# Expert steps rotated by five steps against the attention pass, with the gathered rows combined on GpSimd

**Trace summary.** One profiled execution on the slowest core, in us unless ns is written; L12 is line 12 of the kernel. 1 busy time (PEld: TensorE's weight loads), 2 busy tenths in 40 slices (PEclk: granted clock), 3 DMA queues, 4 the chain that ended last, 5 costly groups with the idle time before them and its releaser, 6 DMA issues. The chain is left out here.

```text
span 4489.4 us, 82707 instructions
## 1 busy us (share of the span) xinstructions
PE 3215.3 (72%) x21496; PEld 2736.2 (61%) x21496; DVE 3180.4 (71%) x9361; ACT 2106.5 (47%) x6246; POOL 846.7 (19%) x1104
## 2 busy tenths in 40 slices
PE   1399999654876868678686867778686866868553
PEld 0278887653765666657575766667576765757431
DVE  5377778353016878777877778787787878887898
ACT  3265457120554645546364554636364554636211
POOL 7211111011223031111203121111303111110100
PEclk9899999775988879788888888888888978888655
DMA  2733323641743434334334333334343433433000
GB/s 88 322 107 115 108 91 108 203 147 49 230 141 127 126 108 133 108 110 128 109 120 128 116 115 122 116 107 124 119 127 107 126 108 118 126 105 102 13 3 3
DMA packets 295817, 523.23 MB, mean 117 GB/s; under 512 B 33051, under 2 KB 170671, under 8 KB 291311
## 3 DMA queue, kind: packets, MB, share of 16 engines
q1 hardware_dynamic: 204463, 410.45, 29.0%
q0 software_dynamic: 21056, 71.35, 4.6%
q10 hardware_dynamic: 69888, 36.72, 2.8%
HBM read 398.84 MB, written 119.54 MB: 115 GB/s over the span
## 5 line engine op out<-in xcount | busy, mean ns | idle before, releaser
L1931 DVE MATCH_REPLACE8 tow_work<-tow_best,tow_work 128x256 f32<-128x256 f32 (+1 forms) x1856 | 984.3, 538 | 0.0
L1925 DVE MAX8 tow_best<-tow_work 128x8 f32<-128x256 f32 (+1 forms) x1856 | 929.6, 542 | 37.5 <-issue 37.5
L1658 ACT ACTIVATE tow_hid<-tow_ps_h,tow_wr 128x128 f32<-128x128 f32 x1984 | 547.9, 379 | 292.2 <-PE tow_ps_h L1362 291.1
L1362 PE MATMUL tow_ps_h<-tow_xs_t,tow_wr 128*128 128x128 f32 x3968 | 624.9, 322 | 27.2 <-ACT tow_xs_t L1631 12.9
L1362 PEld LDWEIGHTS tow_ps_h<-tow_xs_t,tow_wr 128*128 128x128 f32 x3968 | 583.8, 232 | 76.1 <-issue 44.3
L1381 PE MATMUL tow_ps_y<-tow_wr,tow_hid 128*128 128x128 f32 x3968 | 541.5, 291 | 0.0
L1381 PEld LDWEIGHTS tow_ps_y<-tow_wr,tow_hid 128*128 128x128 f32 x3968 | 514.1, 206 | 15.6 <-issue 15.3
L1273 POOL DMA_INDIRECT tow_yg<-scr_xs,tow_pos_g x256 | 252.0, 984 | 663.3 <-DMA scr_xs<-tow_ys 588.6
L1492 PE MATMUL tow_ps_x<-ident,tow_chosen 128*128 128x128 f32 x640 | 123.3, 314 | 242.4 <-DVE tow_chosen L1947 213.1
L1758 ACT COPY tow_ch_t<-tow_ps_x 128x512 f32<-128x512 f32 (+1 forms) x192 | 99.8, 520 | 396.6 <-PE tow_ps_x L1492 393.2
L1260 POOL DMA_INDIRECT scr_xs<-tow_xr,tow_pos_s x256 | 255.1, 996 | 102.2 <-issue 76.8
(11 more groups left out here) (241 smaller groups left out, 6521.1 us busy)
## 6 DMA issues: line engine op xcount, KB each, us to landing
tow_wr<-in_wr SPq DMA_DIRECT2D x496, 514.0 KB, 4.4
att_rel_v<-in_pv SPq DMA_DIRECT2D x128, 256.0 KB, 3.0
scr_xs<-att_zeros POOLq DMA_DIRECT2D x16, 1984.0 KB, 42.7
tow_xs<-scr_xs SPq DMA_DIRECT2D x240, 128.0 KB, 4.8
scr_xs<-tow_ys ACTq DMA_DIRECT2D x240, 128.0 KB, 1.9
att_xg<-scr_xt SPq DMA_DIRECT2D x64, 256.0 KB, 2.7
scr_o<-att_o_t SPq DMA_DIRECT2D x16, 1024.0 KB, 4.9
mix_og<-scr_o SPq DMA_DIRECT2D x16, 1024.0 KB, 6.7
```

The lines of the kernel that those rows point to most:

```text
L1362: last = mm(ps_h[n % 2][:, col(c)], wr[:, s % WB, j, col(c)], xs_t[:, s % 2, col(j)], start=True, stop=True)
L1658: last = nc.scalar.activation(hid[:, s % 2, c, j * P:(j + 1) * P], ps_h[n % 2][:, c * P:(c + 1) * P], ACT.Gelu, bias=wr[:, s % WB, j, 2 * ...
L1925: nc.vector.max(best[:, b, :], src[b]).then_inc(sm["found"], 1)
L1931: nc.vector.match_replace(work[:, b, 0:width], best[:, b, :], src[b], GONE).then_inc(sm["cleared"], 1)
```

**Starting point.**

| what | value |
|---|---|
| median of 3 runs | 4491.02 us |
| profiled execution, its own time | 4491.56 us |
| span of its trace | 4489.4 us |
| PE busy (matmul) | 3215.3 us, 72% |
| PEld busy (weight load) | 2736.2 us, 61% |
| DVE (VectorE) busy | 3180.4 us, 71% |
| ACT (ScalarE) busy | 2106.5 us, 47% |
| POOL (GpSimd) busy | 846.7 us, 19% |

**Computes.**

```python
h = _L0_tok_ref(x, ...)
h = h + _L0_attn_ref(_layernorm(h), ...)
h = h + _L0_ffn_ref(_layernorm(h), ...)     # 16 experts, top 4 of each token, 2 shared experts
h = h + _L1_attn_ref(_layernorm(h), ...)    # 8 heads of 16, SiLU, layer norm on q and k
h = h + _L1_ffn_ref(_layernorm(h), ...)     # top 64 of 512, top 128 of 256, top 64 of 512

# _L0_ffn_ref, the routed part
top_v, top_i = jax.lax.top_k(gate_probs, TOP_K)
top_v = jax.nn.softmax(top_v, axis=-1)
combine = jnp.einsum('tk,tke->te', top_v, jax.nn.one_hot(top_i, E, dtype=x.dtype))
for e in range(E):
    routed = routed + combine[:, e:e + 1] * _mlp(x, re_w1[e], re_b1[e], re_w2[e], re_b2[e])
```

**Modification.** The experts' steps are rotated against the steps of attention and patterns: steps 0 to 13 of a pass do expert steps 5 to 18 of group k, and steps 14 to 18 do expert steps 0 to 4 of group k+1. A shortened pass with five expert steps runs first. The shared experts are added at step 14, and the attention's statistics move to step 18. The gathered rows are multiplied by their weights in one GpSimd operation and summed in three more, in place of 16 operations on VectorE. The tables of top-k rounds and the attention's stages move one or two steps earlier. The store of a group's output is issued at step 8 instead of step 1, and the load of router rows at step 13 instead of 11.

```diff
--- before.py
+++ after.py
@@ -1150,15 +1150,22 @@
 
 
 
-        R0 = {17: (0, 1), 18: (1, 2)}
-        R1 = {0: (2, 5), 1: (5, 8), 2: (8, 10), 3: (10, 13), 4: (13, 16)}
-        R2 = {5: (0, 5), 6: (5, 9), 7: (9, 14), 8: (14, 18), 9: (18, 23), 10: (23, 28), 11: (28, 32)}
-        R3 = {12: (0, 2), 13: (2, 5), 14: (5, 7), 15: (7, 10), 16: (10, 13), 17: (13, 16)}
-        S2 = {3: (0, 1), 5: (2, 3)}
-        SE = {7: (0, 1), 9: (2, 3)}
-        S3 = {11: (0, 1), 13: (2, 3)}
-        S4 = {16: (0, 1), 18: (2, 3)}
-        IN, QKV, TURN, SC, OUT, FIN, S1 = 2, 3, 5, 6, 12, 14, 15
+        R0 = {16: (0, 1), 17: (1, 4), 18: (4, 5)}
+        R1 = {0: (5, 8), 1: (8, 11), 2: (11, 13), 3: (13, 16)}
+        R2 = {4: (0, 5), 5: (5, 9), 6: (9, 13), 7: (13, 17), 8: (17, 21), 9: (21, 26), 10: (26, 32)}
+        R3 = {11: (0, 3), 12: (3, 5), 13: (5, 8), 14: (8, 11), 15: (11, 14), 16: (14, 16)}
+        S2 = {2: (0, 1), 5: (2, 3)}
+        SE = {6: (0, 1), 9: (2, 3)}
+        S3 = {10: (0, 1), 12: (2, 3)}
+        S4 = {15: (0, 1), 18: (2, 3)}
+        IN, QKV, TURN, SC, OUT, FIN, S1 = 1, 2, 4, 5, 11, 13, 14
+        FIRST = 14
+
+        def expert_step(k, more, s):
+
+            if s < FIRST:
+                return k, s + S + 1 - FIRST
+            return (0 if k is None else k + 1) if more else None, s - FIRST
 
         @block.sync
         def _(sp):
@@ -1204,15 +1211,15 @@
             def one_pass(k, f, more_rows, more):
 
                 for s in range(S + 1):
-                    if s == 1 and f is not None:
-                        store(f)
                     if s == 2:
                         shared_rows(k)
+                    if s == 8 and f is not None:
+                        store(f)
                     if s + 1 < RS and s + 1 >= WB:
                         weights(k, s + 1)
                     if XB <= s + 3 < RS:
                         rows(k, s + 3)
-                    if s == 11 and more_rows:
+                    if s == 13 and more_rows:
                         router_rows(k + 2)
                     if more and s >= S + 1 - WB:
                         weights(k + 1, s - (S + 1 - WB))
@@ -1263,7 +1270,7 @@
 
             def gather(k):
 
-                pool.wait_ge(sm["combined"], ONE + k * TOPK)
+                pool.wait_ge(sm["combined"], ONE + k * 4)
                 src = pos[:, k * QT:(k + 1) * QT, :] if isinstance(k, int) else pos[:, ds(k * QT, QT), :]
                 nc.gpsimd.tensor_copy(pos_g[:, :], src.rearrange("p t q -> p (t q)")).then_inc(sm["pos_copied"], 1)
                 wait_apart(pool, cst, sm["pos_copied"], (2 * k + 2 if not isinstance(k, int) or k < G - 2 else G + k) + 1)
@@ -1275,8 +1282,28 @@
                         in_offset=bass.IndirectOffsetOnAxis(ap=pos_g[:, n:n + 1], axis=0),
                     ).then_inc(gathered, 16)
 
+            def combine(k):
+
+                at = ds(k * QT, QT)
+                every = yg[:, :, :].rearrange("p (t q) n -> p t q n", t=QT)
+                pool.wait_ge(gathered, k * (16 * N) + 16 * N)
+                nc.gpsimd.tensor_tensor(yg[:, :, :], yg[:, :, :],
+                                        wk[:, at, :].rearrange("p t q -> p (t q)").unsqueeze(2).broadcast_to([P, N, P]),
+                                        ALU.mult).then_inc(sm["combined"], 1)
+                wait_apart(pool, cst, sm["combined"], k * 4 + 1)
+                nc.gpsimd.tensor_tensor(every[:, :, 0:2, :], every[:, :, 0:2, :], every[:, :, 2:4, :],
+                                        ALU.add).then_inc(sm["combined"], 1)
+                wait_apart(pool, cst, sm["combined"], k * 4 + 2)
+                nc.gpsimd.tensor_tensor(every[:, :, 0, :], every[:, :, 0, :], every[:, :, 1, :],
+                                        ALU.add).then_inc(sm["combined"], 1)
+                wait_apart(pool, cst, sm["combined"], k * 4 + 3)
+                pool.wait_ge(sm["moe_done"], ONE + k + 1)
+                nc.gpsimd.tensor_tensor(h1[:, at, :], h1[:, at, :], every[:, :, 0, :],
+                                        ALU.add).then_inc(sm["combined"], 1)
+
             def one_pass(j, more):
                 gather(j)
+                combine(j)
                 norms_first(j)
                 if more:
                     scatter(j + 2)
@@ -1561,14 +1588,15 @@
                 if s in S4:
                     outputs(f, S4[s][1])
 
-            def one_pass(k, a, f):
-
-                if k is not None:
-                    turn_rows(k, 0)
-                    turn_rows(k, 1)
-                for s in range(S + 1):
-                    if k is not None and s < S:
-                        hidden(k, s)
+            def one_pass(k, a, f, more, begin=0):
+
+                for s in range(begin, S + 1):
+                    ke, e = expert_step(k, more, s)
+                    if ke is not None and e == 0:
+                        turn_rows(ke, 0)
+                        turn_rows(ke, 1)
+                    if ke is not None and e < S:
+                        hidden(ke, e)
                     if a is not None:
                         for u in range(8):
                             if s == SC + 2 + u // 2:
@@ -1583,17 +1611,17 @@
                             input_acts(a, (0, 1))
                     if f is not None:
                         patterns_first(f, s)
-                    if k is not None and s:
-                        expert_out(k, s - 1, 0)
+                    if ke is not None and e:
+                        expert_out(ke, e - 1, 0)
                     if f is not None:
                         patterns_middle(f, a, s)
                     if a is not None:
                         if s == S1:
                             input_acts(a, (2, 3))
-                    if k is not None and s:
-                        expert_out(k, s - 1, 1)
-                    if k is not None and s + 2 < RS:
-                        turn_rows(k, s + 2)
+                    if ke is not None and e:
+                        expert_out(ke, e - 1, 1)
+                    if ke is not None and e + 2 < RS:
+                        turn_rows(ke, e + 2)
                     if f is not None:
                         patterns_last(f, a, s)
                     if a is not None:
@@ -1613,13 +1641,15 @@
 
             pe.wait_ge(keep["w_in"], 16 * keep["w_loads"])
             pe.wait_ge(sm["c_half"], ONE + 1)
-            one_pass(0, None, None)
+            one_pass(None, None, None, True, FIRST)
+            one_pass(0, None, None, True)
             pe.wait_ge(sm["c_in"], ONE + 16 * 11)
-            one_pass(1, 0, None)
-            with pe.Fori(2, G) as k:
-                one_pass(k, k - 1, k - 2)
-            one_pass(None, G - 1, G - 2)
-            one_pass(None, None, G - 1)
+            one_pass(1, 0, None, True)
+            with pe.Fori(2, G - 1) as k:
+                one_pass(k, k - 1, k - 2, True)
+            one_pass(G - 1, G - 2, G - 3, False)
+            one_pass(None, G - 1, G - 2, False)
+            one_pass(None, None, G - 1, False)
 
         @block.scalar
         def _(act):
@@ -1792,18 +1822,20 @@
                 for t in S4.get(s, ()):
                     turn_chosen(2, t, N_OUT)
 
-            def one_pass(k, a, f):
-                if k is not None:
-                    keep_rows(k, 0)
-                for s in range(S + 1):
-                    if k is not None and 2 <= s < RS + 2:
-                        keep_results(k, s - 2)
-                    if k is not None and s + 1 < RS:
-                        keep_rows(k, s + 1)
-                    if k is not None and s < S:
-                        hidden(k, s)
-                    if k is not None and 2 <= s < RS + 2:
-                        store_results(k, s - 2)
+            def one_pass(k, a, f, more, begin=0):
+                for s in range(begin, S + 1):
+                    ke, e = expert_step(k, more, s)
+                    if ke is not None:
+                        if e == 0:
+                            keep_rows(ke, 0)
+                        if 2 <= e < RS + 2:
+                            keep_results(ke, e - 2)
+                        if e + 1 < RS:
+                            keep_rows(ke, e + 1)
+                        if e < S:
+                            hidden(ke, e)
+                        if 2 <= e < RS + 2:
+                            store_results(ke, e - 2)
                     if a is not None and s == TURN + 1:
                         copy_queries_keys(a)
                     if f is not None:
@@ -1812,14 +1844,16 @@
                         attention(a, s, OUT - 1 in S3 and f is not None)
 
             act.wait_ge(keep["w_in"], 16 * keep["w_loads"])
-            one_pass(0, None, None)
+            one_pass(None, None, None, True, FIRST)
+            one_pass(0, None, None, True)
             act.wait_ge(sm["c_in"], ONE + 16 * 11)
             act.wait_ge(sm["gbk_done"], ONE + 2)
-            one_pass(1, 0, None)
-            with act.Fori(2, G) as k:
```

(30 more changed lines are left out.)

**Estimate beforehand.** No engine fills the 200 us pass; the chain at its start lengthens it. Saving 18 to 19 us over some 13.5 passes, about 250 us, less 25 us net for added steps, gives 225 us: 4270 us, range 4180 to 4420.

**Outcome.** New time over old: 0.9342, so faster.

The changed kernel takes 4197.77 us (median of 4 runs, 4189.72 to 4205.71) against 4493.1 us before: a ratio of 0.9342, with an interval of 0.9313 to 0.9372, so about 295 us less. The profiled execution has a span of 4200.6 us.

What follows compares the result with a forecast made beforehand.

Steps and rivals of the forecast that it cites:

- VectorE's wait for the projections: In each pass, VectorE's idle time behind TensorE's late transposes: 8.6 us, forecast to vanish.
- the stall of TensorE before the second attention: TensorE standing 20.1 us per pass before the transposes that need SiLU, read as lengthening the pass.
- GpSimd's four operations: The combine moved to GpSimd, passing 4096 columns: estimated at 5 us, or 10 if two operands halve the rate.
- The chain: Last expert result stored, gather, combine, normalisation, SiLU at a pass's start; forecast to fit in five steps, about 50 us.
- The link that failed: The gather in the chain at a pass's start: 16 issues of 0.98 us, near 20 us with gaps.
- VectorE's wait for scores: In each pass, VectorE waiting 10.5 us for scores that come late after SiLU; perhaps half forecast to go.
- The 16 VectorE operations: The combine taken off VectorE: 16 operations of 348 ns, forecast to save 5.6 us per pass.
- two waits: Among the other waits, loops between engines in attention, which the forecast said would stay.
- the forecast's own three terms: Per pass: 16 VectorE operations, the projections wait and perhaps half the scores wait, together 18 to 19 us of 200.
- the number of passes: The saving per pass was taken over some 13.5 passes, giving about 250 us.
- The five added steps: Expert steps ahead of the first pass, below 53 us and likely 35; with the last pass's changes, 25 us net.

**Why the prediction was right in its time and wrong in one link of the chain.**

**The cause.** The kernel is 295 us faster because VectorE, the busiest engine of the passes, stands idle 16.2 us less and works 4.0 us less in each, so that a pass takes 179.3 us instead of 199.5. The largest part comes from the rotation. It ends a group's experts and their gather well ahead of that group's attention, so the rows are combined early, and VectorE takes the statistics ahead of all top-k rounds of the pass instead of behind six of them and the combine. TensorE's wait for the SiLU that follows fell from 20.1 to 2.3 us per pass, and VectorE's wait for the projections behind it from 8.5 to 1.0.

Three runs, each with one part more, share the gain out. With the new step tables alone (top-k rounds and attention stages earlier, no rotation, combine on VectorE) the kernel took 4409.8 us, a ratio of 0.98 to the kernel before and 90 us less, with TensorE still waiting 20.2 us per pass for SiLU. With the rotation added, and with it the combine and the statistics at step 18, both on VectorE, it took 4236.5 us, a ratio of 0.9415 and 173 us less again, and TensorE waited 2.6 us. The combine on GpSimd brings the ratio to 0.9342, some 33 us more. In another order the shares would differ: GpSimd's combine alone, in the kernel before, gave 54 us.

**What held.** The prediction read the stall of TensorE before the second attention, and VectorE's wait for the projections behind it, as what a pass loses. That was right for both: moving the combine and the statistics one step earlier in the kernel before, and nothing else, cut TensorE's wait from 20.2 to 11.3 us and VectorE's for the projections from 8.5 to 0.1, and the pass by 8.4. GpSimd's four operations were put at 5 to 10 us and took 8.8. The chain was said to fit in the five steps that the rotation gives it; in one pass of the trace after it had 16 us to spare.

**The link that failed.** The prediction named the gather, near 20 us long, as the head of the chain that lengthens the pass. In the kernel before it was not: VectorE waited for gathered rows in 2 of 16 combines. In one pass of that trace the combine began 12 us after the last gather was issued, because six top-k rounds stood ahead of it in VectorE's program. Moving the combine and the statistics one step earlier in the unrotated kernel, ahead of three of these rounds and behind the same gather, gave 4377.1 us, a ratio of 0.9737. The gather was the next limit, and there the rotation gives room: with the new step tables but no rotation, so that the transposes come a step earlier too, VectorE waited 5.7 us per pass for the gather. A wait that the trace charges to the producer's last link does not say which link was late; what the engine in the middle did just before it began has to be read as well.

**A term that came out right by luck.** The prediction let VectorE's wait for scores fall by perhaps half of its 10.5 us, as part of the same chain. It fell from 10.6 to 5.9 us per pass, but for another reason. With the chain shortened alone (combine and statistics one step earlier, unrotated) it stayed at 9.8 us. With the new step tables alone, and TensorE's wait for SiLU as long as before, it fell to 6.0. So the tables shorten this wait, and the prediction did not price them.

**Terms that were mis-sized.** The 16 VectorE operations were counted as 5.6 us per pass, the count times the mean. Their records overlap one another (four take 1.14 us together), and VectorE's busy time fell by 4.0 us per pass. Putting them back on VectorE in the rotated kernel cost 2.9 us per pass, 182.2 against 179.3; the move to GpSimd alone, without the rotation, gave 3.9 us per pass (4445.8 us, a ratio of 0.9875). Some 0.7 us per pass of what VectorE saves is lost again where GpSimd holds up another of its operations, as told in the last section. Against that, two waits fell that the prediction put at nothing: for the shared experts by 1.5 us per pass (47.9 to 28.8 over 13) and for output activations by 1.9 (25.2 to none). So the pass lost 20.1 us where 18 to 19 were forecast; the forecast's own three terms, 5.6, 8.6 and half of 10.5, add up to 19.4.

The rest of the difference to 4270 is the number of passes. The saving was taken for about 13.5; it holds for 15 intervals between groups, 262 us over the last 13 and 47 us over the first two. The five added steps were put at 25 us net. Ahead of group 0 the kernel is 3.3 us longer and behind group 15 16.6 us, 20 us in all. 262 + 47 - 20 = 289 us of span.

**What stays open.** Part of the gain could have come from the experts' matmuls lying beside other stages of attention. In one pass of each trace TensorE reaches the transposes 11.5 us after VectorE's first top-k round of the pass before and 7.6 us after it in the changed kernel, while SiLU lets it start 31.4 and 10.0 us after it: at this stall it is mainly the chain that moved, not TensorE. For the rest of the pass no run separates this. With the statistics of the changed kernel moved behind three top-k rounds, one step before the transposes as in the kernel before, the wait was 8.5 us, the pass 184.8 us and the time 4277.5 us, so the place of the statistics alone is worth 5.5 of the 20.1 us per pass, and most of the gain stays without it. The rotation was not run without the new tables. The later store of a group's output and the later load of router rows came with every rotated run, and none tested them alone.

**What to carry to other kernels.**

When an engine stalls on a chain through others, look at what each engine on the chain did just before its link: work that stands ahead of the link in an in-order program can hold it as well as any producer, and moving the combine and the statistics by one step, alone, showed some 40% of this gain (123 of 295 us). Lead has to be made on both sides, the order of the engine in the middle and the producer's end; where the producer then becomes the limit, as the gather did with the tables alone, rotating the stages against each other gives the room. When several waits fall at once, ask of each which part of the change made it fall: here the wait for scores fell with the tables and the wait for the projections with the chain. Moving work to an idle engine was worth 2.9 to 3.9 us per pass here, where count times mean said 5.6: the records overlapped, and the two engines disturbed each other.

**What the hardware showed.**

While GpSimd adds, VectorE's MAX8 operations, with one input from SBUF, keep their time here, and a selection with two is held up. A timeline of one pass after, VectorE and then GpSimd (start, duration):

```profile
2091.80 1.28 DVE L1949 MAX8 tow_best<-tow_work 128x8 f32<-128x512 f32 x2
...
2094.30 2.29 DVE L1971 SCALAR_TENSOR_TENSOR tow_chosen<-tow_work,tow_oacts 128x512 f32<-128x512 f32 x2
...
2096.52 1.28 DVE L1949 MAX8 tow_best<-tow_acts 128x8 f32<-128x512 f32 x2
```

```profile
2090.06 2.36 POOL L1294 TENSOR_TENSOR tow_yg<-tow_yg 128x1024 f32<-128x1024 f32 x1
2092.57 1.27 POOL L1297 TENSOR_TENSOR tow_yg<-tow_yg 128x512 f32<-128x512 f32 x1
2094.17 1.28 POOL L1301 TENSOR_TENSOR h<-h,tow_yg 128x512 f32 x1 [0.33 <-POOL tow_yg L1297]
```

The two selections (the row of L1971) take 2.29 us where such a pair takes 1.28 elsewhere; the first starts 0.13 us after GpSimd's last sum does. Over the span that selection's mean rose from 684 to 866 ns, and its longest from 693 to 2832; 64 of them cost 11.6 us in all (64 x 182 ns). Over the whole trace 15 selections took over 750 ns, and each of them lies beside an operation of GpSimd's combine; 72 MAX8 operations lie beside one too, and the longest of these took 689 ns. In the unrotated kernel with GpSimd's combine another selection is held up, to a mean of 872 ns from 683; all 13 that took over 750 ns there lie beside such an operation.

The Trainium skill, SBUF — State Buffer, sections "Who interferes with whom" and "SBUF: two separate sides", says that GpSimd instructions that read SBUF and VectorE's instructions with two SBUF inputs lock one pair of ports against each other for a whole instruction. The trace agrees with it: the selection that overlaps a GpSimd sum is 1.0 us longer, and the MAX8 operations keep 1.28 us per pair.

GpSimd's sum of two 128x512 tiles took 1278 ns in the median, against 613 ns for its copy of that size and 692 ns for VectorE's add of that size (the shared experts, one input in PSUM). The Trainium skill, GPSIMD Engine Reference, section "Engine selection", has operations with two inputs as about twice as slow there as on VectorE, and those with one at about line rate. The trace agrees with it for two inputs: 1278 against 692 ns, a factor of 1.8.
